# Expert tiles of two 64-slot units, with the tokens held in the array and the weights streamed

**Profiler page.** How to read it: one execution, slowest core, us unless ns; L and a number is a source line. 1 busy time by engine, 2 the same in 40 slices (tenths; PEclk the granted TensorE clock), 3 DMA queues, 4 the chain that set the end, 5 groups by cost and what they waited for, 6 DMA issues and landing times.

```text
span 261.0 us, 4399 instructions
## 1 busy us (share of the span) xinstructions
PE 195.2 (75%) x1523; PEld 176.3 (68%) x1524; DVE 168.3 (64%) x439; ACT 115.0 (44%) x158; POOL 43.3 (17%) x64
## 2 busy tenths in 40 slices
PE   3899776969969944237963232988799999999990
PEld 3799753645668944236961132987799999999990
DVE  0286856796879989999967998942344444344221
ACT  1459082774588799997106420005221322222210
POOL 8301021000000000000000003581113213113112
PEclk9999975986965555555555555799999999999997
DMA  6979999920000000000007400024300000000000
GB/s 251 328 203 217 209 222 301 328 87 0 3 0 1 3 0 0 0 3 0 3 0 233 135 0 3 32 77 121 122 3 18 21 15 6 1 15 15 30 5 0
DMA packets 15519, 19.64 MB, mean 75 GB/s; under 512 B 1319, under 2 KB 13288, under 8 KB 15248
## 3 DMA queue, kind: packets, MB, share of 16 engines
q1 hardware_dynamic: 12944, 17.00, 23.8%
q0 software_dynamic: 1184, 1.69, 2.0%
q10 hardware_dynamic: 1376, 0.75, 1.1%
HBM read 16.14 MB, written 4.03 MB: 77 GB/s over the span
## 4 chain that ended last, share of the span: by engine, by line
PE 51%; DVE 19%; ACT 15%; DMA 5%; issue 5%; POOL 3%; DVEq 0%; POOLq 0%; ACTq 0%
PE ps L707 14%; PE ps L718 11%; PE ps L534 7%; PE ps L481 5%; PE ps L615 4%; ACT area_d L1432 4%; DMA area_a<-in_x_dram 3%; POOL slots L412 2%; PE ps L582 2%; ACT area_c L1352 2%; PE ps L469 2%; DVE area_c L298 2%; ACT area_c L1356 2%; DVE small L885 2%; DVE area_a L957 2%
## 5 line engine op out<-in xcount | busy, mean ns | idle before, releaser
L707 PE MATMUL ps<-area_a 96*128 96x128 f32 (+1 forms) x384 | 45.7, 274 | 1.2 <-issue 0.7
L707 PEld LDWEIGHTS ps<-area_a 96*128 96x128 f32 (+1 forms) x384 | 44.2, 191 | 1.7 <-issue 1.0
L718 PE MATMUL ps<-w_sb,area_a 128*128 x192 | 33.7, 326 | 0.0
L718 PEld LDWEIGHTS ps<-w_sb,area_a 128*128 128x128 f32 x192 | 30.9, 190 | 0.0
L534 PE MATMUL ps<-area_c,w_t 96*96 96x512 bf16 (+1 forms) x108 | 23.6, 388 | 6.7 <-DVE area_c L879 6.7
L1520 ACT ACTIVATE area_a<-ps 128x768 f32<-128x768 f32 x16 | 13.0, 810 | 35.3 <-PE ps L707 35.3
L422 POOL DMA_INDIRECT out_dram<-area_a x16 | 17.7, 1104 | 62.2 <-DVE area_a L1246 62.2
L1241 DVE TENSOR_TENSOR area_a<-ps,area_c 128x192 f32<-128x192 f32 x16 | 5.7, 357 | 29.5 <-PE ps L718 29.5
L598 PE MATMUL ps<-identb,area_a 96*102 96x96 bf16 x128 | 12.4, 288 | 15.9 <-ACT area_d L1432 13.7
L534 PEld LDWEIGHTS ps<-area_c,w_t 96*96 96x96 bf16 x108 | 12.6, 146 | 17.1 <-DVE area_c L879 7.5
L598 PEld LDWEIGHTS ps<-identb,area_a 96*102 96x102 bf16 x128 | 11.5, 204 | 16.8 <-ACT area_d L1432 14.0
(11 more groups left out here) (233 smaller groups left out, 359.6 us busy)
## 6 DMA issues: line engine op xcount, KB each, us to landing
w_sb<-in_L_ffn_W_dram SPq DMA_DIRECT2D x2, 2304.0 KB
w_sb<-in_L_ffn_W_dram SPq DMA_DIRECT2D x6, 768.0 KB, 11.7
area_a<-in_x_dram SPq DMA_DIRECT2D x2, 1536.0 KB, 10.2
slots<-area_c SPq DMA_DIRECT2D x1, 1568.0 KB, 8.1
area_a<-slots SPq DMA_DIRECT2D x1, 1176.0 KB, 8.3
area_c<-in_L_ffn_b_dram SPq DMA_DIRECT2D x1, 768.0 KB, 8.9
area_d<-in_L_tok_W_dram ACTq DMA_DIRECT2D x1, 576.0 KB, 10.4
area_d<-in_L_attn_w_qkv_dram SPq DMA_DIRECT2D x1, 432.0 KB, 9.6
```

The source lines that it names most:

```text
L707: mm = pe.matmul(ps[:, 2 * k + f // 3, (f % 3) * 128:(f % 3 + 1) * 128], w1_tile[k][0:p, c, f * 128:(f + 1) * 128], xg_t[k][0:p, c, :], st ...
L718: mm = pe.matmul(ps[:, 4 + k, 0:C], h_t[k][:, f, :], w2_sb[:, bass.ds(e, 1), f, :], start=f == 0, stop=f == FC - 1)
```

**Old kernel.**

- median of 3 runs: 263.22 us (263.05 to 263.8)
- profiled execution: 262.76 us, span 261.0 us
- TensorE matmuls busy: 195.2 us (75%), 1523 instructions
- VectorE busy: 168.3 us (64%), 439 instructions
- ScalarE busy: 115.0 us (44%), 158 instructions
- GpSimd busy: 43.3 us (17%), 64 instructions

**Reference program.**

```python
def _L0_ffn_ref(x, Ws, bs, W1, b1, W2, b2):          # x: 64 x 17 x 192, after a layer norm
    xt = x.reshape(-1, d)
    probs = softmax(xt @ Ws + bs, axis=-1)            # 8 experts
    routes, prob_max = argmax(probs), max(probs)      # one expert a token
    h = gelu(einsum('td,edf->etf', xt, W1) + b1[:, None, :], approximate=False)   # 768 wide
    y = einsum('etf,efd->etd', h, W2) + b2[:, None, :]
    out = take_along_axis(y, routes[None, :, None], axis=0)[0]
    return (out * prob_max[:, None]).reshape(b, s, d)
# h = h + _L0_ffn_ref(_layernorm(h), ...)
```

**Patch.** A tile still has 128 slots, but as two units of 64, each with its own expert; each expert's slots are filled up to a multiple of 64, and 12 steps suffice. The tokens are held in the array, each unit in one half of its columns, and the weights stream. The first product's 192 input rows are split into 128 and 64; the two output halves of the 64-row part take one row half of the array each. The weights of a step's first unit are read in place by an address that the expert's number gives; those of its second unit are copied by ScalarE, and VectorE copies the 64-row parts of both. The hidden values come out with tokens on partitions: VectorE adds the bias (now a table on all partitions, loaded in the attention stage), TensorE turns them in six transposes, ScalarE applies Gelu. The loops over steps are unrolled.

```diff
-    SLOT_TILES = (T + E * 127) // 128
-    SLOTS = SLOT_TILES * 128
+    UNIT = 64
+    UNITS = (T + E * (UNIT - 1)) // UNIT
+    STEPS = -(-UNITS // 2)
+    SLOTS = STEPS * 128
+    REST = C - 128
...
-        w1_sb = sb("w1_sb", [128, E, 2, F])
+        w1_sb = sb("w1_sb", [128, E, F])
+        w1_rest = sb("w1_rest", [128, E, FH])
...
+        HT_BANK, Y_BANK, XT_BANK = 4, 6, 7
...
+        def expert_of(engine, t, u):
+            return bass.ds(engine.value_load(unit_expert[0:1, 2 * t + u:2 * t + u + 1], min_val=0, max_val=E - 1), 1)
...
-            sp.dma_start(w1_sb[0:HALF, :, 0, :], w1[:, 0:HALF, :].rearrange("e d f -> d e f")).then_inc(w1_in, 16)
-            sp.dma_start(w1_sb[0:HALF, :, 1, :], w1[:, HALF:C, :].rearrange("e d f -> d e f")).then_inc(w1_in, 16)
-            sp.dma_start(w1_sb[HALF:HALF + 1, :, 0, :], b1.unsqueeze(0)).then_inc(w1_in, 16)
+            sp.dma_start(w1_sb[:, :, :], w1[:, 0:128, :].rearrange("e d f -> d e f")).then_inc(w1_in, 16)
+            for a in range(2):
+                sp.dma_start(w1_rest[a * REST:(a + 1) * REST, :, :],
+                             w1[:, 128:C, a * FH:(a + 1) * FH].rearrange("e d f -> d e f")).then_inc(w1_in, 16)
...
+            sp.wait_ge(av_psum, 4)
+            sp.dma_start(b1_rows.rearrange("p e f -> p (e f)"),
+                         b1.rearrange("e f -> (e f)").partition_broadcast(128)).then_inc(b1_in, 16)
...
-            pe.wait_ge(w2_in, 16 * FC)
-            def turn_tokens(t, k):
-                pe.wait_ge(xg_ready, t + 1)
-                if not isinstance(t, int) or t >= 1:
+            def turn_tokens(t):
+                pe.wait_ge(xg_ready, 2 * t + 2)
+                if t >= 1:
                     pe.wait_ge(xgt_ready, t)
                 for c in range(2):
-                    mm = pe.transpose(ps[0:HALF, 7, c * 128:(c + 1) * 128], xg_n[k][:, c * HALF:(c + 1) * HALF],
-                                      ident[:, :])
+                    mm = pe.transpose(ps[:, XT_BANK, c * 128:(c + 1) * 128],
+                                      xg_n[t % 2][:, c * 128:(c + 1) * 128], ident[:, :])
                 mm.then_inc(xgt_psum, 1)
-            def first_product(t, k):
+            def first_product(t):
+                k = t % 2
+                even = expert_of(pe, t, 0)
                 pe.wait_ge(xgt_ready, t + 1)
-                pe.wait_ge(w1_tile_ready, 2 * t + 2)
-                if not isinstance(t, int) or t >= 2:
-                    pe.wait_ge(h_ready, t - 1)
+                pe.wait_ge(w1_ends_ready, 2 * t + 2)
+                if t >= 2:
+                    pe.wait_ge(g_ready, 4 * (t - 1))
+                for u in range(2):
+                    for a in range(2):
+                        rows = slice(a * REST, (a + 1) * REST)
+                        pe.matmul(ps[unit(u), 2 * k + a, 0:FH], xg_t[k][rows, 1, unit(u)],
+                                  w1_ends[k][rows, u, :], start=True, stop=False)
+                pe.wait_ge(w1_odd_ready, t + 1)
+                for a in range(2):
+                    half = slice(a * FH, (a + 1) * FH)
+                    pe.matmul(ps[unit(0), 2 * k + a, 0:FH], xg_t[k][:, 0, unit(0)], w1_sb[:, even, half],
+                              start=False, stop=True)
+                    pe.matmul(ps[unit(1), 2 * k + a, 0:FH], xg_t[k][:, 0, unit(1)], w1_odd[k][:, half],
+                              start=False, stop=True).then_inc(g1_psum, 1)
+            def turn_hidden(t):
+                pe.wait_ge(g_ready, 4 * t + 4)
+                if t >= 1:
+                    pe.wait_ge(h_ready, t)
                 for f in range(FC):
-                    for c in range(2):
-                        p = HALF + 1 if c == 0 else HALF
-                        mm = pe.matmul(ps[:, 2 * k + f // 3, (f % 3) * 128:(f % 3 + 1) * 128],
-                                       w1_tile[k][0:p, c, f * 128:(f + 1) * 128], xg_t[k][0:p, c, :],
-                                       start=c == 0, stop=c == 1)
-                mm.then_inc(g1_psum, 1)
-            def second_product(t, k):
-                e = pe.value_load(tile_expert[0:1, bass.ds(t, 1)], min_val=0, max_val=E - 1)
+                    mm = pe.transpose(ps[:, HT_BANK + f // 4, f % 4 * 128:(f % 4 + 1) * 128],
+                                      g_sb[t % 2][:, f * 128:(f + 1) * 128], ident[:, :])
+                mm.then_inc(ht_psum, 1)
+            def second_product(t):
+                k = t % 2
+                even = expert_of(pe, t, 0)
                 pe.wait_ge(h_ready, t + 1)
-                if not isinstance(t, int) or t >= 2:
-                    pe.wait_ge(y_done, t - 1)
+                pe.wait_ge(w2_odd_ready, t + 1)
+                if t >= 1:
+                    pe.wait_ge(y_b_done, 2 * t)
                 for f in range(FC):
-                    mm = pe.matmul(ps[:, 4 + k, 0:C], h_t[k][:, f, :], w2_sb[:, bass.ds(e, 1), f, :],
+                    pe.matmul(ps[unit(0), Y_BANK, 0:C], h_t[k][:, f, unit(0)], w2_sb[:, even, f, :],
+                              start=f == 0, stop=f == FC - 1)
+                    mm = pe.matmul(ps[unit(1), Y_BANK, 0:C], h_t[k][:, f, unit(1)], w2_odd[k][:, f, :],
                                    start=f == 0, stop=f == FC - 1)
                 mm.then_inc(g2_psum, 1)
-            turn_tokens(0, 0)
+            turn_tokens(0)
             fill_slots(1, range(4, NT))
             pe.wait_ge(table_ready, 1)
-            first_product(0, 0)
-            turn_tokens(1, 1)
-            first_product(1, 1)
-            second_product(0, 0)
-            turn_tokens(2, 0)
-            def step(t, k, more=2):
-                if more >= 2:
-                    turn_tokens(t + 2, k)
-                if more >= 1:
-                    first_product(t + 1, 1 - k)
-                second_product(t, k)
-            step(1, 1)
-            with pe.Fori(2, SLOT_TILES - 2, 2) as t:
-                step(t, 0)
-                step(t + 1, 1)
-            step(SLOT_TILES - 2, 0, 1)
-            step(SLOT_TILES - 1, 1, 0)
+            pe.wait_ge(w1_in, 48)
+            first_product(0)
+            turn_tokens(1)
+            first_product(1)
+            turn_hidden(0)
+            pe.wait_ge(w2_in, 16 * FC)
+            second_product(0)
+            turn_hidden(1)
+            turn_tokens(2)
+            second_product(1)
+            first_product(2)
+            turn_tokens(3)
+            first_product(3)
+            turn_hidden(2)
+            turn_tokens(4)
+            second_product(2)
+            for t in range(3, STEPS):
+                turn_hidden(t)
+                if t + 2 < STEPS:
+                    turn_tokens(t + 2)
+                if t + 1 < STEPS:
+                    first_product(t + 1)
+                second_product(t)
...
-            def normalise(t, k):
-                if not isinstance(t, int) or t >= 2:
+            v.tensor_scalar(unit_expert[:, :], te_idx[:, :], float(E - 1), None, ALU.min).then_inc(table_ready, 1)
+            def normalise(t):
+                if t >= 2:
                     v.wait_ge(xgt_psum, t - 1)
-                v.tensor_scalar(xg_n[k], xg[:, bass.ds(t, 1), 0:C], xg[:, bass.ds(t, 1), COL_MEAN:COL_MEAN + 1],
-                                xg[:, bass.ds(t, 1), COL_RSTD:COL_RSTD + 1], ALU.subtract, ALU.mult).then_inc(xg_ready, 1)
-            def expert_weights(t, k):
-                if not isinstance(t, int) or t >= 2:
-                    v.wait_ge(g1_psum, t - 1)
-                e = v.value_load(tile_expert[0:1, bass.ds(t, 1)], min_val=0, max_val=E - 1)
-                v.tensor_copy(w1_tile[k][0:HALF + 1, 0, :], w1_sb[0:HALF + 1, bass.ds(e, 1), 0, :]).then_inc(w1_tile_ready, 1)
-                v.tensor_copy(w1_tile[k][0:HALF, 1, :], w1_sb[0:HALF, bass.ds(e, 1), 1, :]).then_inc(w1_tile_ready, 1)
-            def finish(t, k):
-                e = v.value_load(tile_expert[0:1, bass.ds(t, 1)], min_val=0, max_val=E - 1)
+                for to, at in ((slice(0, C), slice(0, C)), (slice(C, 256), slice(128, C))):
+                    v.tensor_scalar(xg_n[t % 2][:, to], xg[:, t, at], xg[:, t, COL_MEAN:COL_MEAN + 1],
+                                    xg[:, t, COL_RSTD:COL_RSTD + 1], ALU.subtract, ALU.mult).then_inc(xg_ready, 1)
+            def weight_ends(t):
+                k = t % 2
+                e = [expert_of(v, t, u) for u in range(2)]
+                if t >= 2:
+                    v.wait_ge(g1_psum, 2 * (t - 1))
+                for u in range(2):
+                    v.tensor_copy(w1_ends[k][:, u, :], w1_rest[:, e[u], :]).then_inc(w1_ends_ready, 1)
+            def hidden_bias(t):
+                k = t % 2
+                e = [expert_of(v, t, u) for u in range(2)]
+                if t >= 2:
+                    v.wait_ge(ht_psum, t - 1)
+                for a in range(2):
+                    v.wait_ge(g1_psum, 2 * t + a + 1)
+                    for u in range(2):
```

(209 more changed lines are left out.)

**Outcome.** Slower: a run takes 6.4% more time than it did.

The changed kernel takes 280.39 us (median of 4 runs, 277.27 to 282.24), the one before 263.13 us beside it: ratio 1.0642, 95% interval 1.0504 to 1.0779. It is slower by 6%, where 252.5 us was forecast.

The account below looks back on a forecast made before the run. VectorE and the first product were to bound a step, likely 5.9 us: tokens at 181.8, about 9 for one chain, nine steps 53, last store 6.5, span near 250.5, plus 2 by the timed clock: 252.5 us, range 243 to 262.

Parts of the forecast that it names:

- the loop: VectorE's serial order in a step: copies, bias adds waiting for the first product, finish, normalise, expert reads; 5.3 to 6.6 us, likely 5.9.
- The wait for the first product's first half: VectorE's wait ahead of its bias adds: 0.7 us if the column halves run side by side, 1.9 if not.
- TensorE's own step: TensorE's work per step of the changed kernel: 5.4 us, or about 3 if the column halves run side by side.
- The overlap of queued instructions: In VectorE's loop of 5.1 us, some 0.6 to 0.8 us taken off as queued instructions overlap.
- Expert numbers and copies: In VectorE's loop: about 0.6 us for reading expert numbers, 0.57 us for two half-size copies of the weight ends.
- the case with the halves side by side: TensorE's column halves run in parallel: first product 1.0 to 1.3 us, VectorE's wait for its first half 0.7.
- The rival: Halves one after another and idle TensorE granted a lower clock: steps of 7.5 us or more, 267 us; slower given 0.11.
- The start of the stage: From the gathered tokens' arrival at 181.8 us, about 9 us for one step's chain end to end.
- the forecast span: The whole kernel's span near 250.5 us, against 261.0 before; 2 us more by the clock of the timed runs.
- the nine further steps: The steps after the first chain of the expert stage: nine of 5.9 us, 53 us.
- the last store: The end of the kernel, after the last step: 6.5 us, as before the change.

**Why the prediction was wrong.**

**The main cause.** VectorE does its work in the order of the program, and in a step of the changed kernel that is: copies of the weight ends (the 64-row parts of the first weights), bias adds to the hidden values, finish (output bias, gate, residual), normalise. TensorE needs the copies for its next first product, and it turns the normalised tokens ahead of that product. VectorE needs the first product for the adds and the second for finish. So the two engines take turns: 7.5 to 8.0 us a step at the full clock, in which TensorE works 5.6 us and VectorE 4.5 to 4.8. Before, TensorE ran without a gap at 4.85 us a tile. The thirteen tiles behind the third took 59.8 us before; the nine steps behind the third took 70.5 in the changed kernel. With copies and normalise both done ahead of finish, one step earlier than needed, and the same work, the kernel took 261.4 us and not 280.4, with 6.2 us a step; with either one moved alone, 280.0 and 280.7 us.

**What bounds the stage was named right and priced wrong.** The prediction named the loop: copies right ahead of the adds, which wait for the first product, which waits for the copies. It gave that loop 5.3 to 6.6 us, likely 5.9. Three terms were off, each in the same direction:

- *The wait for the first product's first half*, put at 0.7 us if the two column halves of TensorE's array (one for each unit of 64 slots) run side by side, is 2.00 us. The prediction took each matmul record of the trace for one matmul of the program, 0.85 ns a column. An f32 matmul is two records (the second product before: 6 in the program a tile, 12 in the trace), so it takes 1.7 ns a column. The halves do run side by side, a pair every 0.32 us, and even so the first product takes 2.3 us, not 1.0 to 1.3, and the second 1.95, exactly as before. TensorE's own step is 5.6 us, not about 3: longer than the 4.85 us before, though for twelve steps.
- *The overlap of queued instructions*, 0.6 to 0.8 us taken off, is not there: VectorE is busy 4.5 to 4.8 us of a step, where its instructions without the reads of expert numbers had come to 4.5 in the sum before anything was taken off.
- *Expert numbers and copies*, put at 1.2 us, take 1.5 to 1.7 us: 0.5 to 0.9 us of idle time in which a read ends, and 0.8 to 0.9 us for the two copies, put at 0.57.

With 1.3, 0.8 and 0.3 to 0.5 us more, the 5.3 us of the case with the halves side by side and 0.8 us taken off becomes 7.7 to 7.9; the step at the full clock that was followed through the trace is 8.0 us: wait 2.0, adds 2.3, handover 0.2, finish 1.2, normalise 0.6, read and copies 1.7.

**The rival had the right half and the wrong half.** The prediction's slower case asked for both: halves of the array one after another, and a lower clock because TensorE is idle in every step; steps of 7.5 us or more, 267 us. The halves ran side by side. The lower clock came, in some of the steps: 0.82 and 9.4 us, where TensorE had been busy 5.6 us of the step before. With TensorE's idle times filled by unused matmuls the clock stayed at 1.00 and the kernel took 275.3 us: some 4 to 5 of the 19 us that the order costs come by way of the clock. The clock alone does not explain the loss, since at the full clock the kernel is still 5% slower than before.

The Trainium skill, page "TensorEngine Tiling (Array Packing)", section "Tiling Modes", says that tiles work independently and can run matmuls in parallel; the trace agrees, with starts 10 ns apart. The same page of the Trainium skill, section "Performance Considerations", warns that tiling speeds up TensorE but not the emptying of PSUM; the trace agrees: the four adds that empty the first product take VectorE 2.3 us a step, as long as the first product itself.

**VectorE's larger amount of work is not the cause in the order as changed.** With two bias adds a step in place of four (the second unit's own bias left out) VectorE had 14 us less to do and the kernel took 280.5 us. With copies and normalise ahead of finish the same cut gave 3.5 us (261.4 to 258.0); there VectorE alone is on the chain of waits of the step looked at, with 31% of it in reads of expert numbers.

**The start of the stage was too short in the sum.** From the arrival of the tokens at about 182 us the prediction gave 9 us to the end of the third tile. In the changed kernel the third tile's finish ended at 199.6 us, 8.8 us later: VectorE came to that tile's normalise at 185.1 us only, since it had waited for the first tile's second product (184.0), and TensorE then still had the second tile ahead of it. Of the 24.7 us between the forecast span (250.5) and the measured one (275.2) these are 8.8; the nine further steps took 70.5 us and not 53, which is 17.5; the last store was 1.4 shorter (the three add up to 24.9, since the forecast was rounded). The 9 us were too few for the kernel before as well, whose third tile ended at 195.8 us: the change itself put that end 3.8 us later. The third and the last finish of the kernel before, of the changed kernel, and of the one with copies and normalise ahead:

```profile
195.36 0.42 DVE L1246 SCALAR_TENSOR_TENSOR area_a<-area_a 128x192 f32<-128x192 f32 x1 [0.28 <-DVE area_a L1241]
255.11 0.42 DVE L1246 SCALAR_TENSOR_TENSOR area_a<-area_a 128x192 f32<-128x192 f32 x1
...
199.19 0.42 DVE L1308 SCALAR_TENSOR_TENSOR area_a<-area_a 128x192 f32<-128x192 f32 x1
269.65 0.42 DVE L1308 SCALAR_TENSOR_TENSOR area_a<-area_a 128x192 f32<-128x192 f32 x1
...
200.94 0.42 DVE L1308 SCALAR_TENSOR_TENSOR area_a<-area_a 128x192 f32<-128x192 f32 x1
253.97 0.42 DVE L1308 SCALAR_TENSOR_TENSOR area_a<-area_a 128x192 f32<-128x192 f32 x1
```

How much of the start is the same ring and how much the longer chain of a tile (adds and transposes of the hidden values that were not there before) was not tried.

**Why fewer steps give so little even in the better order.** With copies and normalise ahead of finish the ring that is left is adds 2.3, copies and normalise 1.2, transposes of the tokens 0.4, first product to its first half 1.9: 6.2 us with the handovers. The nine steps behind the third take 53.0 us there, as the forecast had it, and 6.8 less than the thirteen tiles of before; but the third tile ends at 201.4 us, 5.6 later than before, and that takes most of it back: 261.4 against 262.6 us, a gain of 0.5%. That the steps met the forecast's sum is luck, seven of 6.3 us on average and two short last ones. The span was still 9.0 us above the forecast one (259.5 against 250.5), and the start accounts for it.

**What to carry to other kernels.**

When an engine that works in order takes a second part in a loop, write the loop as a ring: the last thing that it does in a step must not be something that the other engine needs ahead of its next product. Here two such things had to move; moving either one only let the other take its place, so an experiment that moves one and shows nothing does not acquit the order. And before a duration is scaled from a trace, count its records against the matmuls in the program.

**What the runs showed of the hardware that was not expected.**

- An f32 matmul is two records (72 in the program, 144 in the trace), and each of them takes 0.85 ns a column at the full clock (192 columns in 0.163 us). An f32 transpose is one record.
- The first 128 x 64 matmul pair behind the four 64 x 64 ones takes 0.47 us where the following ones take 0.32, and the 64 x 64 group takes 0.88 us for two units, two halves and two records each.
- The granted clock fell to 1.2 GHz for the first product of some steps (a pair of 384 columns then takes 0.63 us, against 0.32 us at 2.4 GHz), after steps in which TensorE had stood idle for no more than 1.1 and 1.3 us at a time. Between the second product and the next first product (213.95 to 217.45 us) it did eight transposes, 1.3 us, and nothing else; the step ahead, with the same in it, kept 2.4 GHz. With the idle times filled by unused matmuls, and with copies and normalise ahead of finish, it stayed at 2.4 GHz.
- Reading an expert's number into a register takes VectorE's sequencer 0.51 us (0.30, 0.19 and 0.02), six times a step. Part of that runs under VectorE's earlier instructions: when the adds were cut from 2.3 to 1.1 us, 0.99 us of idle time appeared behind them, in which two reads ended.
